# A graph layer with linear attention and a mixture of experts: the first four output tiles grown together, and 11 of 25 adjacency lots moved behind the projections

## The chip, the cores and the metric

The kernel runs on one core of one Trainium2 chip. The metric is the device time of one execution in microseconds (us), lower is better. The engines that matter are TensorE (PE, with its weight loads PEld), VectorE (DVE), ScalarE (ACT), GpSimd (POOL) and SyncE (SP), which issues nearly all DMAs.

## The reference

Cut to what matters; N = 1250 nodes, D = 512, 21250 edges, 8 heads of 64 with 32 slices, 8 experts of which 2 are taken.

```python
xn = layernorm(x)
support = xn @ gnn_w
gnn = segment_sum(support[dst] * edge_weight[:, None], src) + gnn_b   # edges are sorted by dst
mid = heads(xn @ W_in + b_in)
q, k, v = softmax(mid @ Wq, -1), softmax(mid @ Wk, -2), mid @ Wv
mix = merge(q @ (k.T @ v)) @ W_out + b_out
x = x + gnn + mix
h = layernorm(x)
pooled = sum(h * softmax(h @ attn_w + attn_b, axis=0), axis=0)
g = top2(softmax(pooled @ gate_w + gate_b)), made to sum to 1
y = x + sum over the 2 experts of g[e] * gelu(gelu(h @ w1[e] + b1[e]) @ w2[e] + b2[e])
```

## The kernel before

**Tiles.** The 1250 rows are T = 10 tiles of 128. Float32 products that must be exact are made of three fast ones: each operand is rounded by ScalarE (`_hi`) and VectorE subtracts to get the rest (`_lo`); hi*hi, hi*lo and lo*hi are added in a PSUM bank. So each rounded tile costs a ScalarE cast and a VectorE subtraction.

**The adjacency matrix** A (edge weights summed by the two ends of an edge) is made in 25 lots of ten blocks of five rows. For a lot VectorE builds one-hot tiles (`edge_tiles`, L1142, L1146, L1150), TensorE multiplies them (`adj_signal`, L571, 30 small matmuls), ScalarE drains the bank into one of three stage buffers (`groups`, L811), and SP writes the buffer to DRAM (L380). From there A is read back by tiles of 128 rows into `AT` (L388, L395): row tile k holds the rows of A that meet support tile k in the output product. Row tile k can be read once the lots with its rows have landed (`rows_read`). A row of A belongs to the node whose support is read, so a row tile is the stationary operand as the product wants it.

**The projections.** For each tile t TensorE turns xn (`turn_x`, L513), makes support (`project`, L588) and q and k (L616, L588), and turns the softmaxed q of two tiles before (`turn_q`, L579). VectorE and ScalarE drain: `round_x` (L841) and `rest_x` (L1077) make `x_t_hi` and `x_t_lo`, `softmax_q` (L1163), `rest_support` (L1170), `share_q` (L1176), `run_k` (L1187), `normalise`. `SLOTS` says in which of three places of a tile a lot is taken: none for tiles 0 to 2, three for each of tiles 3 to 9 (21 lots), and four in places behind the loop.

**k's chain.** The running maximum of k over rows is turned (`k_max_t`), reduced, spread (`k_max_b`), subtracted from k (L1228) and exponentiated (L902); W_v W_out is made meanwhile (L631). Then `kxn` = exp(k)^T xn (L644) with `k_sum`, `turn_kxn` (L664), `mid_t` (L702), `z` (L715).

**The output.** For output tile m TensorE runs 30 matmuls of `a_hi`, `a_lo` with `sup_hi`, `sup_lo` over the ten row tiles (L690 to L692) and six of q with z (L738 to L740). `round_a` and `rest_a` cast and subtract the 128 columns of A of that output tile, in all ten row tiles at once; so the first output tile waits for all of A. For each output tile VectorE adds x, normalises and scores (L1352 to L1369), ScalarE does square root (L941) and the exponential of a running pooling (L823, L828); TensorE turns the normalised tile (`turn_x2`, L723). Then follow the gate and the experts, which the change leaves alone.

**Order.** Every engine runs its list of instructions in the order written. Waits are on semaphores. A PSUM bank has a list of uses (`uses`): a use waits until the one before it is drained. Where the window of listed edges didn't hold all edges (`missing_i` not 0), a branch on TensorE, VectorE and SP builds A anew; with these inputs it isn't taken.

## Time and profile before

| | us |
|---|---|
| time, median of 3 runs | 338.15 |
| the three runs | 336.02, 338.15, 338.2 |
| the profiled execution | 333.73 |
| its span | 332.0 |
| TensorE busy in the span | 289.9 (87%) |
| VectorE busy | 231.5 (70%) |
| ScalarE busy | 142.6 (43%) |

The busy time of TensorE is that of its matmuls as recorded; they overlap each other, so the time that a product takes is read from start to start. "Idle before, releaser" is the time that an engine stood still before an instruction, and what it waited for.

### The profile page before, as it was taken

How to read it: one execution, taken by the hardware profiler on the slowest of the kernel's cores; microseconds unless marked ns; L12 is line 12 of the kernel's file. 1: busy time of each engine (PE TensorE's matmuls, PEld its weight loads, DVE VectorE, ACT ScalarE, POOL GpSimd, SP SyncE). 2: the span in 40 equal slices, each digit the busy share in tenths (PEclk: the TensorE clock that was granted, in tenths of full speed). 3: DMA queues.
4: the chain of work that ended last, by engine and by line, in shares of the span. 5: the costliest groups of instructions: out<-in, count | busy, mean ns of one | idle time of the engine just before them, and what ended most of it. 6: DMA issues, size and time to landing. Idle time of an engine off the chain costs nothing.

```text
span 332.0 us, 5437 instructions
## 1 busy us (share of the span) xinstructions
PE 289.9 (87%) x2091; PEld 227.9 (69%) x2091; DVE 231.5 (70%) x479; ACT 142.6 (43%) x253; POOL 14.2 (4%) x33
## 2 busy tenths in 40 slices
PE   0999959969999948998989999999995399999994
PEld 0887748857787825455848888888883278878882
DVE  4788999979999957913346777777776325535775
ACT  0533412434324334313232567777763148744432
POOL 5071000000000001000000000000000000000000
PEclk9999998999999978999999999999997569999998
DMA  7940002576999992849700000000000270000222
GB/s 240 377 137 23 0 0 50 80 150 118 151 114 155 123 152 35 209 88 288 289 0 2 0 0 3 0 0 3 0 0 0 74 244 0 2 0 32 96 98 87
DMA packets 43945, 28.37 MB, mean 85 GB/s; under 512 B 34644, under 2 KB 36079, under 8 KB 43919
## 3 DMA queue, kind: packets, MB, share of 16 engines
q1 hardware_dynamic: 42095, 26.45, 36.4%
q10 hardware_dynamic: 1344, 1.18, 1.2%
q0 software_dynamic: 480, 0.39, 0.5%
q8 instruction: 17, 0.28, 0.4%
q14 instruction: 9, 0.07, 0.1%
HBM read 19.20 MB, written 8.81 MB: 84 GB/s over the span
## 4 chain that ended last, share of the span: by engine, by line
PE 65%; DVE 16%; DMA 10%; ACT 3%; issue 2%; SPq 2%; DVEq 0%; ACTq 0%
PE bank L777 9%; DMA adjacency<-stage 8%; PE bank L800 8%; PE bank L690 7%; PE bank L692 7%; PE bank L691 7%; PE bank L644 5%; PE bank L588 4%; PE bank L571 3%; PE bank L535 2%; SPq L380 1%; PE bank L631 1%; DVE stats L1034 1%; DVE hot_space L1150 1%; PE bank L740 1%
## 5 line engine op out<-in xcount | busy, mean ns | idle before, releaser
L690 PE MATMUL bank<-sup_hi,a_hi 128*128 128x512 f32 x100 | 39.9, 399 | 0.5 <-DVE a_lo L1293 0.5
L692 PE MATMUL bank<-sup_hi,a_lo 128*128 128x512 f32 x100 | 39.1, 391 | 0.0
L691 PE MATMUL bank<-sup_lo,a_hi 128*128 128x512 f32 x100 | 38.9, 389 | 0.0
L811 ACT COPY stage<-bank 125x500 f32<-125x500 f32 x25 | 14.4, 577 | 44.5 <-PE bank L571 35.1
L571 PEld LDWEIGHTS bank<-hot_space 128*128 128x128 bf16 x750 | 21.5, 97 | 13.8 <-issue 13.6
L571 PE MATMUL bank<-hot_space 128*128 128x50 bf16 x750 | 23.5, 185 | 7.1 <-DVE hot_space L1150 7.0
L1150 DVE TENSOR_TENSOR hot_space<-hot_space,wgt_b 128x1500 bf16<-128x1500 bf16 x25 | 23.3, 933 | 0.0
L690 PEld LDWEIGHTS bank<-sup_hi,a_hi 128*128 128x128 f32 x100 | 18.8, 188 | 4.4 <-issue 0.9
L921 ACT CAST a_hi<-adj_space 128x1280 fp32r<-128x1280 f32 x9 | 11.4, 1267 | 24.4 <-PE bank L740 23.5
L692 PEld LDWEIGHTS bank<-sup_hi,a_lo 128*128 128x128 f32 x100 | 18.8, 188 | 4.0
L691 PEld LDWEIGHTS bank<-sup_lo,a_hi 128*128 128x128 f32 x100 | 18.8, 188 | 3.6
L1146 DVE TENSOR_TENSOR hot_space<-key_h,iota_h 128x1280 bf16<-128x1280 f16 x25 | 20.5, 818 | 0.0
L644 PE MATMUL bank<-xn,x_space 128*128 128x512 f32 x40 | 17.9, 599 | 1.6 <-ACT x_space L902 1.6
L1430 DVE TENSOR_TENSOR hid_lo<-hid,hid_hi 128x512 fp32r<-128x512 f32 (+1 forms) x12 | 7.2, 604 | 13.8 <-ACT hid_hi L978 13.7
L777 PE MATMUL bank<-x_hi,w_hi 128*128 128x512 f32 (+1 forms) x48 | 12.3, 381 | 4.8 <-ACT w_hi L960 4.8
L644 PEld LDWEIGHTS bank<-xn,x_space 128*128 128x128 f32 x40 | 7.4, 190 | 9.8 <-issue 9.8
L1293 DVE TENSOR_TENSOR a_lo<-adj_space,a_hi 128x1280 fp32r<-128x1280 f32 x9 | 13.4, 1492 | 0.5 <-DVE neg L1369 0.3
L877 ACT CAST sup_hi<-bank 128x512 fp32r<-128x512 f32 x10 | 5.9, 587 | 17.7 <-PE bank L588 17.7
L992 ACT ACTIVATE post<-pre 128x512 f32<-128x512 f32 x10 | 6.3, 632 | 15.4 <-DVEq L1460 15.4
L777 PEld LDWEIGHTS bank<-x_hi,w_hi 128*128 128x128 f32 x48 | 8.6, 199 | 6.2 <-issue 4.8
L800 PE MATMUL bank<-w_hi,hid_lo 128*128 128x512 f32 x40 | 12.6, 394 | 0.0
L1457 DVE TENSOR_TENSOR pre<-bank,e_b 128x512 f32<-128x512 f32 x10 | 6.9, 692 | 8.0 <-PE bank L800 8.0
(255 smaller groups left out, 646.2 us busy)
## 6 DMA issues: line engine op xcount, KB each, us to landing
adj_space<-adjacency SPq DMA_DIRECT2D x9, 625.0 KB, 7.3
adjacency<-stage SPq DMA_DIRECT2D x25, 218.8 KB
x_sb<-in_x SPq DMA_DIRECT2D x10, 256.0 KB, 8.1
out_y<-x_a SPq DMA_DIRECT2D x7, 256.0 KB
w_in_t<-in_w_in_turned ACTq DMA_DIRECT2D x1, 1024.0 KB, 8.3
adj_space<-in_L_gnn_weight SPq DMA_DIRECT2D x4, 256.0 KB, 7.5
adj_space<-in_L_mix_W_out SPq DMA_DIRECT2D x1, 1024.0 KB, 7.5
w_in_sb<-in_L_mix_W_in SPq DMA_DIRECT2D x1, 1024.0 KB, 7.8
```

The lines of the kernel that those rows point to most:

```text
L571: last = mm(pt(("adj", g))[:, SPAN * i:SPAN * (i + 1)], hot_row[:, g % RING, i], hot_col[:, g % RING, k, i], start=(k == 0), stop=(k == 2))
L588: last = mm(pt(use)[:], x_part[:, c, :], w_part[:, c, :], start=(first and i == c == 0), stop=(i == 2 and c == C - 1))
L644: last = mm(pt(("kxn", h))[:], k_sb[:, t, P * h:P * h + P], xn[:, t, :], start=(t == 0), stop=(t == T - 1))
L690: mm(pt(("out", m))[:], hi, sup_hi[:, k, :], start=(k == 0), stop=False)
L691: mm(pt(("out", m))[:], hi, sup_lo[:, k, :], start=False, stop=False)
L692: mm(pt(("out", m))[:], lo, sup_hi[:, k, :], start=False, stop=False)
L777: last = mm(pt(("hid", i))[:, 0:n1 - n0], w[:, e, half, c, :], x2[:, c, n0:n1], start=(w is w1_hi and x2 is x2_hi and c == 0), stop=(w is ...
L800: last = mm(pt(use)[:], a[:, HC * e + c, P * m:P * m + P], w[:, e, c, :], start=(e == 0 and a is hid_hi and w is w2_hi and c == 0), stop=( ...
L811: cp(out_ap, in_ap).then_inc(drained[turn[use][0]], 1)
L1146: tt(hot_row[:, slot].rearrange("p q (n two) -> p q n two", two=2), key_h[:, tiles].unsqueeze(2).to_broadcast([P, Q, P // 2, 2]), key_pair ...
L1150: tt(hot_col[:, slot].rearrange("p k q (n two) -> p k q n two", two=2), hot_place[:, g % 2].rearrange("p q (n two) -> p q n two", two=2).u ...
L1293: tt(a_lo[m % 2][:], AT[:, :, P * m:P * m + P], a_hi[m % 2][:].bitcast(F32), ALU.subtract).then_inc(S("a_lo"), 1)
```

## The change

It reorders the work in five places.

1. `SLOTS`: each of tiles 4 to 9 takes two lots, in its first and third place, tile 3 takes two in its second and third; 14 lots (`LOTS_BEFORE`) lie before the end of the projections. The other 11 have places of their own behind.
2. Output tiles 0 to 3 (G = 4) are grown together in four PSUM banks: `first_outs(k)` adds what row tile k gives to all four, 12 matmuls, as soon as that row tile is there. For this ScalarE and VectorE round 512 columns of one row tile (`round_rows`, `rest_rows`) in place of 128 columns of all. Row tile 0 comes before `kxn`; 1 to 9 come between `kxn`, the turned kxn, mid and z, and behind; the 11 lots lie among them. Output tiles 4 to 9 run as before.
3. SP reads row tiles 4 to 7 between the late lots, 8 and 9 behind the last. Row tile 6 waits for two row tiles to be used (its space held their rounded copies), row tile 7 for GpSimd to clear the pad, which waits for three.
4. The branch on missing edges comes right behind the 14th lot, and late reads take their DRAM matrix by a register (`both[whole]`).
5. ScalarE drains k's half of the bank before support; W_v W_out is spread around k's chain; the q parts of output tiles 0 to 3 come behind all row tiles; banks of `covered`, `k_sum`, `kxn`, `kxn_t`, `mid_t`, `z` move; the count of missing edges comes one place later; the turned x2 tiles come one or more tiles later.

```diff
-    SLOTS = [0, 0, 0] * 3 + [1, 1, 1] * (T - 3) + [1, 1, 1, 1, 0, 0]
+    SLOTS = [0, 0, 0] * 3 + [0, 1, 1] + [1, 0, 1] * (T - 4) + [1] * 11
+    LOTS_BEFORE = sum(SLOTS[:3 * T])
+    G = 4
...
-            at = lambda k: max(last(k) // (RB * Q) + 2, sum(SLOTS[:3 * T]) if k >= FREE else 0)
-            return [k for k in range(T) if at(k) == g]
-        EARLY = [k for g in range(NG) for k in rows_read(g)]
+            return [k for k in range(T) if last(k) // (RB * Q) + 2 == g]
+        READ_EARLY = [k for g in range(LOTS_BEFORE) for k in rows_read(g)]
+        READ_LATE = [k for k in range(T) if not any(k in rows_read(g) for g in range(NG))]
...
+        ROW_SLOT = [0, 1, 2, 3, 4, 5, 6, 3, 5, 6]
...
-            for g in range(NG):
-                wait_drained(sp, ("adj", g))
-                for a, b in STAGE_PARTS:
-                    sp.dma_start(adj_blocks[g * Q:g * Q + Q, a:b].rearrange("b q l -> q b l"),
-                                 stage[a:b, g % 3]).then_inc(S(f"adj_out{g % 3}"), 16)
-                for k in rows_read(g):
-                    if k == FREE:
-                        wait_filled(sp, ("qk", T - 1))
-                    for i in range(3):
-                        if g - 2 - i >= 0:
-                            sp.wait_ge(S(f"adj_out{i}"), 32 * ((g - 2 - i) // 3 + 1))
-                    sp.dma_start(AT[:, k, 0:N], adj[P * k:P * (k + 1), :]).then_inc(S(f"adj_in{k}"), 16)
-            sp.dma_start(w_in_sb[:], w_in.rearrange("(c p) n -> p c n", p=P)).then_inc(S("w_in_in"), 16)
-            for i in range(3):
-                sp.wait_ge(S(f"adj_out{i}"), 32 * ((NG + 2 - i) // 3))
-            sp.wait_ge(S("at_pad"), 2)
-            for k in range(len(EARLY), T):
-                rows = min(P, N - P * k)
-                sp.dma_start(AT[0:rows, k, 0:N], adj[P * k:P * k + rows, :]).then_inc(S(f"adj_in{k}"), 16)
+            def send_lots(lots, source):
+                for g in lots:
+                    wait_drained(sp, ("adj", g))
+                    for a, b in STAGE_PARTS:
+                        sp.dma_start(adj_blocks[g * Q:g * Q + Q, a:b].rearrange("b q l -> q b l"),
+                                     stage[a:b, g % 3]).then_inc(S(f"adj_out{g % 3}"), 16)
+                    for k in rows_read(g):
+                        if k == FREE:
+                            sp.wait_ge(S("rows_done"), 2)
+                        if k > FREE:
+                            sp.wait_ge(S("at_pad"), 2)
+                        for i in range(3):
+                            if g - 2 - i >= 0:
+                                sp.wait_ge(S(f"adj_out{i}"), 32 * ((g - 2 - i) // 3 + 1))
+                        sp.dma_start(AT[:, k, 0:N], source(k, P)).then_inc(S(f"adj_in{k}"), 16)
+            send_lots(range(LOTS_BEFORE), lambda k, rows: adj[P * k:P * k + rows, :])
...
+                for k in READ_EARLY:
                     sp.wait_ge(S(f"adj_in{k}"), 16)
-                    sp.dma_start(AT[:, k, :], far[P * k:P * (k + 1), :]).then_inc(S("adj_again"), 16)
-                sp.wait_ge(S("adj_again"), 16 * T)
+                    sp.dma_start(AT[:, k, 0:N], far[P * k:P * (k + 1), :]).then_inc(S("adj_again"), 16)
+                sp.wait_ge(S("adj_again"), 16 * len(READ_EARLY))
             with sp.Else():
                 sp.nop()
             sp.sem_inc(S("rows_whole"), 1)
+            wait_filled(sp, ("support", T - 1))
+            sp.dma_start(w_in_sb[:], w_in.rearrange("(c p) n -> p c n", p=P)).then_inc(S("w_in_in"), 16)
+            whole = sp.value_load(missing_i[0:1, 1:2], min_val=0, max_val=1)
+            of_whole = lambda k, rows: both[bass.ds(whole, 1)][:, P * k:P * k + rows, :].rearrange("o r n -> (o r) n")
+            send_lots(range(LOTS_BEFORE, NG), of_whole)
+            for k in READ_LATE:
+                rows = min(P, N - P * k)
+                lots = (P * k + rows - 1) // (RB * Q) + 1
+                for i in range(3):
+                    sp.wait_ge(S(f"adj_out{i}"), 32 * ((lots + 2 - i) // 3))
+                sp.dma_start(AT[0:rows, k, 0:N], of_whole(k, rows)).then_inc(S(f"adj_in{k}"), 16)
...
+            pool.wait_ge(S("rows_done"), 3)
...
+            def product_vo(p):
...
+            pe.wait_ge(S("w_out_in"), 16)
+            product_vo(0)
+            turn_q(T - 2)
+            product_vo(1)
...
+            product_vo(2)
+            product_vo(3)
...
+            def first_outs(k):
+                pe.wait_ge(S("rows_lo"), k + 1)
+                wait_drained(pe, ("support", k))
+                hi, lo = rows_hi[ROW_SLOT[k]], rows_lo[ROW_SLOT[k]]
+                for m in range(G):
+                    if k == 0:
+                        wait_free(pe, ("out", m))
+                    cols = slice(P * m, P * m + P)
+                    mm(pt(("out", m))[:], hi[:, cols], sup_hi[:, k, :], start=(k == 0), stop=False)
+                    mm(pt(("out", m))[:], hi[:, cols], sup_lo[:, k, :], start=False, stop=False)
+                    last = mm(pt(("out", m))[:], lo[:, cols], sup_hi[:, k, :], start=False, stop=False)
+                last.then_inc(S("rows_done"), 1)
+            first_outs(0)
+            LOTS_IN = {(0, 3): 0, (0, 7): 1, (1, 1): 2, (1, 4): 3, (1, 7): 4, (1, 9): 5}
...
+            first_outs(1)
+            adj_signal(slot_groups(3 * T + 6))
...
             turn_kxn(1)
-            def out_rows(m, ks):
-                for k in ks:
-                    if m == 0:
-                        pe.wait_ge(S("a_lo"), k + 1)
-                        wait_drained(pe, ("support", k))
-                    hi, lo = a_hi[m % 2][:, k, :], a_lo[m % 2][:, k, :]
-                    mm(pt(("out", m))[:], hi, sup_hi[:, k, :], start=(k == 0), stop=False)
-                    mm(pt(("out", m))[:], hi, sup_lo[:, k, :], start=False, stop=False)
-                    mm(pt(("out", m))[:], lo, sup_hi[:, k, :], start=False, stop=False)
-            wait_free(pe, ("out", 0))
+            first_outs(2)
+            adj_signal(slot_groups(3 * T + 7))
...
-            out_rows(0, range(T))
+            adj_signal(slot_groups(3 * T + 8))
+            first_outs(3)
...
+            adj_signal(slot_groups(3 * T + 9))
+            first_outs(4)
+            adj_signal(slot_groups(3 * T + 10))
+            for k in range(5, T):
+                first_outs(k)
...
+            TURNS = {G: [0], G + 1: [1, 2], G + 2: [3, 4], G + 3: [5], G + 4: [6]}
...
+            for t in range(T):
+                groups(3 * t)
+                if t + 1 < T:
+                    round_x(t + 1)
+                if t >= 1:
+                    ease_qk(t - 1)
+                    exp_q(t - 1)
+                wait_filled(act, ("support", t))
+                cp(sup_hi[:, t, :], pt(("support", t))[:]).then_inc(S("sup_hi"), 1)
+                groups(3 * t + 1)
+                groups(3 * t + 2)
...
+            ease_qk(T - 1)
+            drain_vo(0)
+            drain_q_t(T - 2)
+            drain_vo(1)
+            exp_q(T - 1)
...
+                if k >= 7:
+                    act.wait_ge(S("rows_done"), {7: 4, 8: 6, 9: 7}[k])
+                act.wait_ge(S(f"adj_in{k}"), 16)
+                cp(rows_hi[ROW_SLOT[k]][:], AT[:, k, 0:G * P]).then_inc(S("rows_hi"), 1)
...
+            round_rows(0)
+            drain_vo(2)
+            drain_vo(3)
...
+            round_rows(1)
             for h in range(2):
-                for k in range(2):
-                    groups(3 * T + 2 + 2 * h + k)
+                for k in (0, 1) if h == 0 else (2, 3, 4, 5):
...
+            groups(3 * T + 6)
+            round_rows(3)
+            groups(3 * T + 7)
+            round_rows(4)
             round_q(0)
-            round_a(1)
             round_q(1)
+            groups(3 * T + 8)
+            round_rows(5)
+            round_rows(6)
...
+            groups(3 * T + 9)
+            groups(3 * T + 10)
+            for k in range(7, T):
+                round_rows(k)
+            round_a(G)
+            round_q(2)
+            round_q(3)
+            ROUNDED = {0: [G + 1], 2: [G + 2], G: [G + 3], G + 1: [G + 4], G + 2: [G + 5]}
+            ROUNDED_Q = {0: [G], 1: [G + 1], 2: [G + 2], G: [G + 3], G + 1: [G + 4], G + 2: [G + 5]}
+            DRAINED = {2: [0], G: [1, 2], G + 1: [3, 4], G + 2: [5], G + 3: [6]}
...
+                if t == 5:
+                    count_missing()
+                edge_tiles(slot_groups(3 * t + 2))
+            rest_support(T - 1)
+            share_q(T - 2)
+            run_k(T - 2)
+            softmax_q(T - 1)
...
+            def rest_rows(k):
+                v.wait_ge(S("rows_hi"), k + 1)
+                tt(rows_lo[ROW_SLOT[k]][:], AT[:, k, 0:G * P], rows_hi[ROW_SLOT[k]][:].bitcast(F32), ALU.subtract
+                   ).then_inc(S("rows_lo"), 1)
...
+            rest_rows(0)
...
+            share_q(T - 1)
+            edge_tiles(slot_groups(3 * T))
+            edge_tiles(slot_groups(3 * T + 1))
...
+            edge_tiles(slot_groups(3 * T + 2))
+            rest_rows(1)
...
+            edge_tiles(slot_groups(3 * T + 3))
+            rest_rows(2)
+            for k in (4, 5, 6):
+                edge_tiles(slot_groups(3 * T + k))
...
+            edge_tiles(slot_groups(3 * T + 7))
+            rest_rows(3)
+            edge_tiles(slot_groups(3 * T + 8))
...
+            rest_rows(4)
+            rest_q(0)
+            rest_q(1)
+            edge_tiles(slot_groups(3 * T + 9))
+            rest_rows(5)
+            for h in range(2):
+                v.wait_ge(S("z_hi"), h + 1)
+                tt(z_lo[h][:], pt(("z", h))[:], z_hi[:, h, :].bitcast(F32), ALU.subtract
+                   ).then_inc(drained[turn[("z", h)][0]], 1)
+            edge_tiles(slot_groups(3 * T + 10))
+            for k in range(6, T):
+                rest_rows(k)
+            rest_a(G)
+            rest_q(2)
+            rest_q(3)
...
+            RESTS = {0: [G + 1], 2: [G + 2], G: [G + 3], G + 1: [G + 4], G + 2: [G + 5]}
+            RESTS_Q = {0: [G], 1: [G + 1], 2: [G + 2], G: [G + 3], G + 1: [G + 4], G + 2: [G + 5]}
+            TURNED = {2: [0], G: [1, 2], G + 1: [3, 4], G + 2: [5], G + 3: [6], G + 4: [7, 8]}
```

## Rows read from the trace of the kernel before

**Rows 1.** Windows of two stretches: us, busy (count) per engine, granted clock, DMA.

```profile
173.40:251.30 77.90, 77.83 (x358) 64.24 (x359) 56.19 (x122) 48.55 (x66) 0.00 (x0) 1.00 0.00 1
...
115.00:133.40 18.40, 12.12 (x119) 7.52 (x118) 12.54 (x26) 8.19 (x18) 1.49 (x2) 0.81 0.68 93
```

**Rows 2.** Waits of TensorE, 47 to 174 us: total us, times, longest.

```profile
PE bank L571 <- DVE hot_space L1150: 7.0, 5, 2.7
PE bank L579 <- DVE q_buf L1178: 6.0, 3, 4.0
PE bank L644 <- ACT x_space L902: 1.6, 1, 1.6
PE bank L702 <- DVE x_space L1282: 1.3, 1, 1.3
PE bank L738 <- DVE z_lo L1340: 0.7, 1, 0.7
PE bank L690 <- DVE a_lo L1293: 0.5, 1, 0.5
PE bank L664 <- ACT x_space L909: 0.3, 1, 0.3
```

**Rows 3.** Timeline, TensorE, the first turned q: start, duration, idle before.

```profile
46.70 0.41 PE L579 MATMUL bank<-ident,q_buf 128*128 128x128 f32 x2 [1.34 <-DVE q_buf L1178]
```

**Rows 4.** The chain of work: start, us of it, what.

```profile
49.27 1.41 PE bank L571 x30
...
51.60 3.27 PE bank L588 x12
54.87 0.77 PE bank L571 x30
...
59.48 0.26 PE bank L579 x2
...
60.97 2.78 PE bank L588 x12
...
68.37 0.26 PE bank L579 x2
...
97.43 9.29 DMA adjacency<-stage
...
123.65 0.66 PE bank L579 x2
...
125.04 4.79 PE bank L631 x8
...
167.15 3.45 PE bank L715 x8
```

**Rows 5.** Timeline of one projected tile, VectorE and ScalarE.

```profile
90.66 0.42 DVE L1163 TENSOR_REDUCE q_red<-bank 128x8 f32<-128x256 f32 x1
...
92.06 0.41 DVE L1142 TENSOR_TENSOR hot_space<-place_h,iota_h 128x500 bf16<-128x500 f16 x1
92.38 0.59 ACT L841 CAST x_t_hi<-bank 128x512 fp32r<-128x512 f32 x1
...
93.97 0.69 DVE L1077 TENSOR_TENSOR x_t_lo<-bank,x_t_hi 128x512 fp32r<-128x512 f32 x1
...
100.41 0.42 DVE L1163 TENSOR_REDUCE q_red<-bank 128x8 f32<-128x256 f32 x1
```

**Rows 6.** Timeline, the last lot's drain and the last two reads.

```profile
143.92 0.57 ACT L811 COPY stage<-bank 125x500 f32<-125x500 f32 x1 [4.56 <-PE bank L571]
...
149.75 0.80 SPq L395 DMA_DIRECT2D adj_space<-adjacency  x2
```

**Rows 7.** Reads of row tiles, issue to landing: L395, then L388.

```profile
DMA to landing us min/median/max: 7.6/7.6/7.6
...
DMA to landing us min/median/max: 5.2/6.9/9.7
```

**Rows 8.** Timeline, ScalarE, a table load in the output tiles.

```profile
220.33 1.28 ACT L823 ACT_TABLE_LOAD   x1
```

More of the change, by code:

```diff
@@ L42, in build @@
     NG = NB // Q
-    IW = 160
+    IW = 250
     EP = 125
@@ new lines, in _ @@
+            for t in range(T):
+                groups(3 * t)
+                if t + 1 < T:
+                    round_x(t + 1)
[6 more added lines that the diff above has]
+                groups(3 * t + 2)
+                if t == 0:
+                    for k in range(3, T):
+                        root(k)
+                if t >= 2:
+                    drain_q_t(t - 2)
```

389 lines of the change are left out of this document (191 added, 198 removed).

## The prediction

> **What bounds the kernel now.** I read the span in stretches first. From 173.4 us to 251.3 us, where nine of the ten output tiles are made, TensorE is busy 77.83 of 77.90 us at full clock [rows 1]: nothing can be won there, and only lost. The change acts between 47 us, where the first lot of the adjacency matrix is multiplied, and 173.4 us. So I read next who kept TensorE waiting in that stretch [rows 2]: 17.4 us in seven places. 7.0 us are waits for a lot's one-hot tiles from VectorE. 6.0 us are waits for a softmaxed q tile, 4.0 us of that in one piece behind the last projection: ScalarE sat in line for the DMA of an earlier lot to free a stage buffer, and q's exponential was queued behind it. The rest belongs to k's chain (1.6), kxn turned (0.3 and 1.3), z (0.7) and the second output tile (0.5). Last I read the chain of work for pieces that took longer than the same piece elsewhere [rows 4], which is time at the lower clock: from 115 to 133.4 us the granted clock averages 0.81 [rows 1], so part of it ran at 1.2 GHz instead of 2.4.
>
> The change removes no TensorE work: the same 25 lots, projections and output products run, in another order. So I count lost TensorE time before and after, not work.
>
> **What can go.** Waits: 17.4 less the 1.3 of q's first tile [rows 3], which the change doesn't touch: 16.1. Low clock, from [rows 4]: the first lot took 1.41 against 0.77 (0.64), the projection behind it 3.27 against 2.78 (0.49), W_v W_out 4.79 where eight instructions of the same form took 3.45 for z (1.34), three pairs of transposes 0.66 against 0.26 (1.2): together 3.7. Sum 19.8 us. Each came behind a wait that the new order means to remove.
>
> **What is lost after, part by part.**
>
> *Two lots for each projected tile instead of three.* A tile with three lots and no wait takes TensorE 8.89 us (59.48 to 68.37), a lot 0.77 [rows 4], so it needs 8.12 with two. VectorE's round is 9.75 us (90.66 to 100.41) and a lot costs it 1.91 (92.06 to 93.97) [rows 5]; without one it has 7.84 of work. But the middle lot stood between sup_lo and x_t_lo and hid a chain: from the end of the first lot's tiles (90.66), the lot's product, the turned x, the drain of the lot and the cast on ScalarE end at 92.97, 2.31 us later, while VectorE now arrives after 1.40. It stalls 0.9 there, its round is 8.8, and TensorE loses 0.7 in each of five tiles: 3.4 us. Ends: 0 (TensorE-bound) and 8.2, if the round stays 9.75. In the first tile the lots are asked for faster than VectorE makes them: between the lots it has 2.6 of other work (93.97 to 100.41 less two lots) and 1.91 against TensorE's 3.9, then 1.91 against 1.0: 0.7 and 0.9, with 0.4 of hops 2.0; ends 0 and 3.6. The count of missing edges, moved one place down, now follows the product it waits for.
>
> *k's chain.* TensorE has W_v W_out (3.45 at full clock) and the first row tile of outputs (twelve matmuls, 2.78 as in a projection [rows 4]) to do while VectorE and ScalarE take maximum, subtraction and exponential. I take 0; if the cover fails, the old 1.6 or even the 4.0 comes back [rows 2]. ScalarE's cast of the first row tile waits for SP's branch on missing edges, and two drains and k's exponentials are queued behind it; SP reaches the branch behind lot 13, with fourteen lots sent instead of twenty-five, so I charge nothing, 1.3 at most (the wait that came behind TensorE's own branch [rows 2]). The branch moves on TensorE, VectorE and SP; on SP the W_in load and lots 14 on are behind it, and W_in is not wanted for some 35 us.
>
> *Eleven lots among kxn, row tiles, mid and z.* TensorE meets a lot about every 4 us; VectorE needs 1.91, plus the sum over k (before the third), the turned kxn (before lot 21) and z_lo (before lot 24). Followed in order I find waits of 0.2, 0.5 and 0.2: 0.9, ends 0 and 4. GpSimd's clearing of the pad now waits for three row tiles; row 7's read waits for that and has 15 us of room.
>
> *The last two row tiles.* This is the new wait. Lots 23 and 24 are separated by one row tile only, then four row tiles (5 to 8) lie between lot 24 and row tile 9. Count from lot 24's start. Row tiles 5 to 7 end 0.8 + 3 x 2.75 = 9.0 later. Lot 23 was drained 2.1 before; a lot's write landed 5.2 after its drain (drain ending 144.49, the read that waits for it issued 149.75 [rows 6]), so row tile 8 is asked for at 3.1, lands 7.6 after issue [rows 7], needs a cast of 0.59 and a subtraction of 0.69 [rows 5] and hops: 12.1. TensorE waits 3.1 and ends the tile at 14.8. Lot 24 is drained at 1.6, landed at 6.8, row tile 9 read at 14.4, ready at 15.8: 1.0 more. Together 4.1. Ends: 0, if the reads land in their best 5.2 and the writes faster, and 10.4, with a write of 9.29 [rows 4] and a read of 9.7 [rows 7]. Those are loaded times, and here few transfers are left, so I stay near 5.2 and 7.6.
>
> The Trainium skill speaks against that wait: "DMA: Bandwidth & Descriptors", in "Anatomy of one DMA", puts a transfer at about 2.0 us plus its bytes at 436 GB/s, by which the last row tile's 478 KB would be an estimate of 3.1 us. By that the 4.1 fall away and the result would be 4.1 us lower. This trace has 7.6 for that transfer, and I go by it.
>
> *The output tiles 4 to 9.* Their products are the same, but four tiles now end within 6 us and VectorE and ScalarE must catch up. VectorE's round is 6.2 us busy (56.19 over nine tiles [rows 1]) and, with a whole table load of 1.28 [rows 8] waited for, 7.5: take 6.85, against TensorE's 8.66 (77.90 over nine). Output tile 7's a_lo comes behind tiles 0 to 4. These begin 1.6 after the last row tile; five rounds less two a_lo (1.7 each at 0.69 for 512 columns [rows 5]) and four x2_lo (0.7 each), which they don't carry, end at 29.7. TensorE wants it behind four q parts (1.4 each) and three tiles, at 32.1 with the turned tiles. So 2.4 of room and nothing lost. At the end VectorE leaves tile 8 some 0.5 late: 0.5, ends -0.5 and 1.5.
>
> **Sum.** Lost after: 2.0 + 3.4 + 0 + 0.9 + 4.1 = 10.4, and 0.5 at the end. Gain 19.8 - 10.4 - 0.5 = 8.9 us. The profiled execution took 333.73 us (span 332.0 and 1.7 around it): 324.8. The three timed runs lie at 336.02 to 338.2, so the profile was a quick one; on their median the same 8.9 give 338.15 - 8.9 = 329.2 us.
>
> **Rivals.**
> *Nothing waits for the last rows.* If the DMAs, now quiet, land in their best times, and TensorE sets the projection round, 4.1 + 3.4 come back: 321.7. For it: the 5.2 in [rows 7]. Against: both reads of this size late in the kernel took 7.6.
> *The last rows come loaded.* Write 9.29, read 9.7: 6.3 more, 335.5. For it: aw_b and the second read of x follow on the same queue. Against: they follow, and the lot traffic is over.
> *The clock falls.* Waits of 2 and 5 us were followed by the low-clock pieces of [rows 4]; two waits of 4.1 in sum before 5 us of products could double those: about 3 us, 332. For it: the wait at 49.27 was only 2.2 us. The Trainium skill has it as a rule, "TensorE: Matmul & The Clock Gate", section "HAM oscillation": bursts of matmuls between DMA waits run at half clock. The trace agrees in those two places.
> *The change doesn't relieve the projections.* VectorE's stall grows until the round is 9.75 again, and the lots only move: 4.8 more, 334.0. Against: ScalarE has slack there.
> *Slower: the catch-up becomes the bound.* ScalarE changes tables twice a tile, 1.28 each [rows 8]. In the trace each load runs ahead of the wait. If they fell behind it, the round would grow by 2.6 to 9.4: five tiles up to output tile 7 make 12.8 less the room of 2.4 = 10.4, two more 0.7 each, and the end 1.5 late: 13.3 lost, 342.5. It decides from a round above 8.66. For it: four tiles at once, where the old order had one. Against: the loads of before.
>
> **How the numbers follow.** Forecast 0.58, quick rows 0.14, loaded rows 0.10, clock 0.06, no relief 0.06, catch-up 0.06. The forecast's own bounds reach about 4 us to either side; with the quick rows and the loaded rows the range is 321 to 335.5. About 1% is what timing this kernel can tell from no change, so faster ends at 334.8. That takes forecast, quick rows, clock, no relief for the most part, less a tenth of the first for mishaps: 0.82; within 1%: loaded rows, part of no relief: 0.12; slower: 0.06.
>
> **What would show it.** TensorE's waits for one-hot tiles in 47 to 108 us fall from 7.0 to about 5; the 4.0 behind the last projection and the 1.6 before kxn are gone, and W_v W_out takes about 3.5. The last projection ends near 108 instead of 117. TensorE waits for rows_lo of row tiles 8 and 9, some 3 and 1 us, between 172 and 180, and the last output tile's products end near 241 instead of 251. The prediction is wrong if the rows' wait is above 8 us, if TensorE waits for a_lo in output tiles 6 to 9, or if VectorE's round in the projections stays above 9.3.

## The result and the profile after

| | median us | lowest to highest | runs |
|---|---|---|---|
| before, beside the runs of after | 337.08 | 334.21 to 338.2 | 4 |
| after | 320.0 | 319.05 to 322.97 | 4 |

The ratio is 0.9515 (95% interval 0.9469 to 0.9561): 17.1 us faster between the medians, where 8.9 were forecast; the time lies 1.0 us below the range. The profiled execution took 320.94 us (span 319.2), so between the two profiled executions it is 12.8. A ratio is taken over the executions that lie within 1.5% of the quickest of their kernel, a median over all of them.

TensorE's waits from 47 to 180 us after the change, which answer to [rows 2] (total us, times, longest):

```profile
PE bank L602 <- DVE hot_space L1255: 4.6, 8, 0.7
PE bank L654 <- issue: 1.0, 1, 1.0
PE bank L691 <- DVE rows_lo L1363: 0.9, 1, 0.9
PE bank L544 <- DVE xn L1144: 0.2, 1, 0.2
```

17.4 us in seven places have become 6.7 in four. All waits for the later q tiles, for k's chain, for the turned kxn and for z are gone. New are 1.0 us of TensorE's own sequencer at the branch on missing edges, and 0.9 for row tile 8.

The stretches, which answer to [rows 1] (us, then busy time and count of TensorE, its weight loads, VectorE, ScalarE and GpSimd, granted clock, DMA share, GB/s):

```profile
47.00:108.00 61.00, 56.80 (x625) 46.07 (x625) 54.96 (x116) 20.61 (x47) 0.00 (x0) 1.00 0.61 89
108.00:117.00 9.00, 8.00 (x43) 4.82 (x39) 5.41 (x11) 6.17 (x12) 0.00 (x0) 1.00 0.73 162
117.00:164.00 47.00, 46.48 (x453) 30.97 (x452) 35.90 (x59) 13.49 (x25) 1.49 (x2) 1.00 0.77 115
164.00:180.00 16.00, 15.09 (x92) 12.14 (x88) 4.50 (x7) 5.40 (x8) 0.60 (x3) 1.00 0.68 203
180.00:238.50 58.50, 58.50 (x275) 48.14 (x273) 49.74 (x116) 42.63 (x61) 0.00 (x0) 1.00 0.05 19
```

The granted clock is 1.00 (2.4 GHz) in every one; the 0.81 of [rows 1] is gone, and the output tiles lose nothing.

Row tile 8, which answers to [rows 6, 7]: SP issues its read (the first line spans the two issues, of row tiles 8 and 9), ScalarE casts it when it has landed, TensorE goes on behind VectorE's subtraction; row tile 9's cast follows (start, duration, idle before):

```profile
167.42 4.01 SPq L442 DMA_DIRECT2D adj_space<-adjacency  x2
...
172.51 0.62 ACT L973 CAST rows_hi<-adj_space 128x512 fp32r<-128x512 f32 x1 [6.59 <-DMA adj_space<-adjacency]
...
173.91 0.50 PE L691 MATMUL bank<-sup_hi,rows_hi 128*128 128x512 f32 x1 [0.91 <-DVE rows_lo L1363]
...
175.34 0.62 ACT L973 CAST rows_hi<-adj_space 128x512 fp32r<-128x512 f32 x1 [2.21 <-DMA adj_space<-adjacency]
```

The read landed about 5.0 us after its issue; [rows 7] has 7.6.

To compare executions I cut each trace at five marks on TensorE's timeline (the first turned q of [rows 3]; the last projection; kxn's first product; the last output tile's products; the experts' first product) and took starts and ends of those rows. "Again" are second profiled executions of the same two kernels, from the runs below.

| stretch, us | before | before again | after | after again |
|---|---|---|---|---|
| start to first turned q | 46.70 | 46.62 | 46.23 | 46.42 |
| to the end of the projections (21 or 14 lots) | 70.59 | 71.74 | 61.36 | 61.35 |
| to kxn | 16.12 | 20.91 | 9.41 | 9.51 |
| to the last output tile's end | 117.88 | 117.85 | 121.67 | 121.79 |
| to the experts' first product | 14.13 | 14.33 | 15.14 | 14.99 |
| experts' products | 61.64 | 60.51 | 60.46 | 60.50 |
| sum behind the first turned q | 280.36 | 285.34 | 268.04 | 268.14 |

The gain behind the first turned q is 12.3 us against the first execution of before and 17.3 against the second. The two executions of after agree within 0.1. Those of before differ by 5.0, and the two stretches that are longer are the projections (1.2) and from there to kxn (4.8); the experts' products, which no run changes, took 1.1 less. They take 60.5 to 61.8 in all profiled executions, so about one microsecond of a sum behind the mark is theirs and tells nothing of an edit.

### The profile page after: what moved, and what is told of

The parts are those of the page before. It is cut to its first block, busy times and chain, and to the rows that moved or that the text cites. A ratio compares the mean times of both kernels' runs of the same rounds, so it can differ in the third digit from the quotient of the medians.

```text
span 319.2 us, 5449 instructions
## 1 busy us (share of the span) xinstructions
PE 284.9 (89%) x2091; PEld 224.4 (70%) x2091; DVE 231.3 (72%) x477; ACT 142.1 (45%) x250; POOL 14.5 (5%) x33
## 4 chain that ended last, share of the span: by engine, by line
PE 62%; DVE 24%; ACT 5%; issue 4%; DMA 3%; SPq 1%; DVEq 0%; ACTq 0%
PE bank L769 11%; PE bank L833 9%; PE bank L856 8%; PE bank L704 6%; PE bank L602 5%; PE bank L619 3%; DVE hot_space L1255 3%; PE bank L566 2%; DVE hot_space L1251 2%; PE bank L691 2%; PE bank L692 2%; PE bank L693 2%; DVE x_t_lo L1181 2%; DMA adj_space<-adjacency 2%; DVE xn L1144 2%
## 5 line engine op out<-in xcount | busy, mean ns | idle before, releaser
L769 PE MATMUL bank<-sup_hi,a_hi 128*128 128x512 f32 x60 | 23.9, 398 | 0.0
L769 PE MATMUL bank<-sup_hi,a_lo 128*128 128x512 f32 x60 | 23.4, 391 | 0.0
L769 PE MATMUL bank<-sup_lo,a_hi 128*128 128x512 f32 x60 | 23.4, 390 | 0.0
L691 PE MATMUL bank<-sup_hi,rows_hi 128*128 128x512 f32 x40 | 16.4, 410 | 0.9 <-DVE rows_lo L1363 0.9
L833 PE MATMUL bank<-x_hi,w_hi 128*128 128x512 f32 (+1 forms) x48 | 12.3, 380 | 5.2 <-ACT w_hi L1064 5.2
L692 PE MATMUL bank<-sup_lo,rows_hi 128*128 128x512 f32 x40 | 15.6, 391 | 0.0
L693 PE MATMUL bank<-sup_hi,rows_lo 128*128 128x512 f32 x40 | 15.6, 391 | 0.0
L1363 DVE TENSOR_TENSOR rows_lo<-adj_space,rows_hi 128x512 fp32r<-128x512 f32 x10 | 6.9, 689 | 10.4 <-ACT rows_hi L973 10.3
L769 PEld LDWEIGHTS bank<-sup_hi,a_lo 128*128 128x128 f32 x60 | 11.3, 188 | 2.4
L769 PEld LDWEIGHTS bank<-sup_lo,a_hi 128*128 128x128 f32 x60 | 11.3, 188 | 2.3
L769 PEld LDWEIGHTS bank<-sup_hi,a_hi 128*128 128x128 f32 x60 | 11.3, 188 | 2.2
```

Source lines behind the costliest of these rows:

```text
L691: mm(pt(("out", m))[:], hi[:, cols], sup_hi[:, k, :], start=(k == 0), stop=False)
L692: mm(pt(("out", m))[:], hi[:, cols], sup_lo[:, k, :], start=False, stop=False)
L693: last = mm(pt(("out", m))[:], lo[:, cols], sup_hi[:, k, :], start=False, stop=False)
L769: mm(pt(("out", m))[:], a[:, k, :], sup[:, k, :], start=(k == 0 and i == 0), stop=False)
L833: last = mm(pt(("hid", i))[:, 0:n1 - n0], w[:, e, half, c, :], x2[:, c, n0:n1], start=(w is w1_hi and x2 is x2_hi and c == 0), stop=(w is ...
```

## The experiments

Two suspects came out of this: the size of the wait for the last rows, and the way from the profiled execution to the median. "Behind the mark" below means the sum behind the first turned q, 268.1 for the changed kernel; "to kxn" is the third stretch.

**The changed kernel again.** No edit.

> The changed kernel once more, unchanged. The forecast for it was 329.2 us, the measured median 320.0. Between the two profiled executions lie 12.8 us (333.73 and 320.94), between the two medians 17.1 (337.08 and 320.0). Theory: the executions of both kernels scatter over some 4 us, the profiled one of the kernel before fell low in its own scatter, and a second set of runs gives a median between 319.5 and 323, with a gain over the kernel before of 13 to 17 us. Rival: the slower runs of the kernel before contain clock losses that the change removes; then the kernel before keeps its distance of 3 to 4 us between its quickest run and its median, and the changed kernel's runs lie within 1.5 us of each other.

320.11 us (318.75 to 321.32), on a chip where the kernel before took 331.68 (328.94 to 332.98): ratio 0.9655 [0.9573, 0.9736], a gain of 11.6. The changed kernel repeated itself to 0.1 us, the kernel before came out 5.4 us quicker than in the first set. The theory had the median and missed the gain; the rival had the changed kernel's runs within 1.5 us of each other, and they spread over 2.6. It is the kernel before whose time moves, between sets of runs (5.4) more than within one (4.0).

**The kernel before again.** No edit.

> The kernel before once more, unchanged, for its scatter. Its first set of runs had a median of 337.08 us (334.21 to 338.2), the set beside the last experiments 331.68 (328.94 to 332.98, the shorter ones at a granted clock of 0.957, the longer at 0.944 to 0.948), while the changed kernel gave 320.0 and 320.1 beside them. Theory: the kernel before has places that go one way or the other from execution to execution, waits of TensorE with a fall of the clock behind them between 47 and 134 us, and the changed kernel has none; then this execution's profile differs from the first one's (span 332.0) mainly in those stretches, and its median lies between 329 and 338. Rival: the whole span stretches evenly (each stretch by 1 to 2 per cent), as a slower memory or clock would do; then the changed kernel should have scattered as far.

336.24 us, beside 336.7 for the other runs of it (0.9986 [0.9953, 1.002]). Its profiled execution was a long one (span 336.9), and the table above shows where: to kxn. TensorE's waits from 47 to 174 us there:

```profile
PE bank L579 <- DVE q_buf L1178: 8.1, 2, 7.4
PE bank L571 <- DVE hot_space L1150: 6.6, 5, 2.7
PE bank L644 <- ACT x_space L902: 1.6, 1, 1.6
PE bank L571 <- ACT stage L811: 1.4, 2, 1.2
```

The piece behind the last projection, 4.0 us in [rows 2], is 7.4 here, and two lots wait for a bank that ScalarE had not drained (1.4): 4.8 more together, of the 5.9 by which the two stretches are longer. What ScalarE waited for, from 47 to 174 us, in the first execution of before:

```profile
ACT stage L811 <- DMA adjacency<-stage: 9.4, 5, 3.5
```

in the second:

```profile
ACT stage L811 <- DMA adjacency<-stage: 26.9, 11, 4.8
```

and in the changed kernel, where no drain waits for a lot's DMA any more:

```profile
ACT stage L867 <- PE bank L602: 56.1, 25, 4.0
ACT sup_hi L947 <- PE bank L619: 10.6, 7, 1.6
```

So theory, not rival, for these two: they differ mainly in one place, 4.0 us in one and 7.4 in the other, and the profile that the forecast was made from had the smaller price. It is not the only such place. The run with W_in sent earlier, below, has the instructions of the kernel before up to lot 22. Its projections took 74.3 us (70.6 and 71.7 here), at a mean granted clock of 0.93 over them (0.98 in both here), and its wait for q behind them was 6.3. The changed kernel's projections took 61.3 to 61.4 us in each of the five profiled executions with its `SLOTS`.

**ScalarE's order alone**, in the kernel before, at the last projected tile (t is T - 1).

```diff
 cp(sup_hi[:, t, :], ...)
+drain k and exponentiate q, tiles T - 2 and T - 1
 groups(3 * t + 1)
 groups(3 * t + 2)
-drain k and exponentiate q, tile T - 2 (tile T - 1 one pass later)
 drain the turned q, tile T - 3 (the others later)
```

> The kernel before with one thing moved on ScalarE: in the last projected tile the drains of k and the exponentials of q for tiles 8 and 9 stand ahead of the last two lots' drains instead of behind them. In two executions of the kernel before these two drains waited for a stage buffer, that is for the DMA of an earlier lot, until 119.8 us (span 332.0) and until 124.7 us (span 336.9), and TensorE's wait for q's tile behind the last projection was 4.0 and 7.4 us. Theory: that queue on ScalarE is what the kernel before loses there and what makes its executions differ, and the first profile showed it at its smallest; then the wait for q's tile falls below 1 us, k's chain starts that much sooner, and the time falls by 4 to 8 us, more on a chip where the kernel before takes 336 to 338 than where it takes 329 to 333. Rival: the buffers are late whatever ScalarE does first, the lots behind wait in their place (TensorE for the bank of a lot, or the row tiles for the last lots), and less than 1.5 us is gained.

335.11 us, 0.9 faster (0.9954 [0.9919, 0.9989]): the rival's number, though not by its way. TensorE's wait behind the projections now reads

```profile
125.47 0.69 PE L579 MATMUL bank<-ident,q_buf 128*128 128x128 f32 x2 [5.95 <-ACT q_t L896]
```

It waits for the drain of the turned q tile 7, which I had left behind the lots' drains. So the wait moved to the next instruction in ScalarE's line.

**The whole of that order.**

```diff
 drain k and exponentiate q, tiles T - 2 and T - 1
+drain the turned q, tiles T - 3 to T - 1
 groups(3 * t + 1)
 groups(3 * t + 2)
-drain the turned q, tiles T - 3 to T - 1 (two of them later)
```

> The kernel before with the last two lots' drains on ScalarE put behind all that TensorE wants from ScalarE at the end of the projections: the drains of k and q's exponentials of tiles 8 and 9, and the drains of the turned q tiles 7, 8 and 9. The run that moved only the first of these gained 0.9 us, and its trace shows TensorE waiting 6.0 us for the drain of the turned q tile 7, which was still behind the lots. Theory (ScalarE's line for stage buffers): from the last projection's end to kxn it was 16.1, 20.9, 18.2 and 18.2 us in four executions; now it is 11 to 14 in any, and the time falls by 3 to 7 us. Rival (late buffers cost the same wherever they stand): the stage stays above 15 us, because W_v W_out's drains or the next lots wait instead, and less than 1.5 us is gained.

334.05 us, 2.3 below the 336.37 of the kernel before beside it. The ratio, 0.9856 [0.9785, 0.9926] or 4.8 us, as the theory has it, rests on two of the four executions (332.42 and 330.35; the other two took 335.68, which is the profiled one, and 336.78), so the size of the gain is not settled. To kxn the profiled one took 15.35 us, above the theory's 11 to 14; behind the mark it took 282.1, between the 280.4 and 285.3 of the kernel before. TensorE's waits, 47 to 174 us:

```profile
PE bank L579 <- DVE q_buf L1186: 3.5, 3, 1.3
PE bank L644 <- ACT x_space L910: 2.6, 1, 2.6
PE bank L571 <- ACT stage L811: 1.5, 2, 0.8
```

The long wait for q is gone: none is above 1.3. Part of it came back, as 2.6 us for k's exponential (1.6 before) and 1.5 for lots' banks. So the order is a cause of that wait, and late buffers are one too.

**The load alone**, in the kernel before: no row reads among the lots.

```diff
-at = lambda k: max(last(k) // (RB * Q) + 2, sum(SLOTS[:3 * T]) if k >= FREE else 0)
+at = lambda k: max(last(k) // (RB * Q) + 2, sum(SLOTS[:3 * T]) if k >= FREE else 20)
```

> The kernel before with the reads of rows 0 to 5 (625 KB each), which SP sends between the lots of the projections, all sent behind lot 20, the last of the projections. Theory (the queue): the lots' own writes get slow because those reads share their queue, whose engines were busy 83 to 92 per cent of 47 to 117 us; without them ScalarE's waits for stage buffers (9.4 and 26.9 us in two executions) fall below 3 us before lot 20, the wait for q's tile falls from 4.0 to 7.4 us to below 1.5, and the time falls by 3 to 6 us, unless the late lots, now behind 3.7 MB of reads, give 1 to 3 us of it back. Rival (ScalarE's order, or the writes themselves): buffers are as late as before, or the wait for q stays above 3 us, and the time within 1.5 us.

332.82 us, ratio 0.9872 [0.9834, 0.991], 4.3 us. Behind the mark the profiled execution took 283.2, again between the two of the kernel before, so its trace does not show where the gain lies. The buffers were still waited for, and so was q: ScalarE from 47 to 126 us, then TensorE from 47 to 174, then the stretch itself:

```profile
ACT stage L811 <- DMA adjacency<-stage: 7.1, 4, 3.2
```

```profile
PE bank L579 <- DVE q_buf L1178: 4.5, 2, 3.8
PE bank L571 <- DVE hot_space L1150: 3.4, 2, 2.7
PE bank L702 <- DMA w_in_sb<-in_L_mix_W_in: 2.7, 1, 2.7
```

```profile
47.00:117.00 70.00, 64.21 (x824) 52.75 (x821) 64.21 (x128) 24.43 (x54) 0.00 (x0) 0.96 0.84 72
```

Between theory and rival again. The 16 DMA engines are as busy at 72 GB/s (0.84) as with the reads (0.83 at 113 GB/s in the first execution of before), and SP sends nothing but lots in that stretch, so the lots' writes alone keep them so; the place sits at its small price here, and W_in, now behind the late reads, takes 2.7 us back. How often it would reach the high price without the reads one profile cannot say.

**ScalarE's old order in the changed kernel.**

```diff
-if t >= 1: ease_qk(t - 1); exp_q(t - 1)
 cp(sup_hi[:, t, :], ...)
 groups(3 * t + 1)
 groups(3 * t + 2)
+if t >= 1: ease_qk(t - 1); exp_q(t - 1)
```

> The changed kernel with ScalarE's old order in the projections: k's drain and q's exponential behind the cast of the support rows and behind the tile's lots. Theory: with 14 lots instead of 21 in the projections no lot's drain waits for a stage buffer any more (in the changed kernel ScalarE waited for that 0 us, in two executions of the kernel before 9.4 and 26.9), so the order costs nothing: within 1 us of the 320.1. Rival: the order is what took the q waits away; undone, waits for q's tile of 3 us or more are back.

322.83 us (320.0 and 320.1 without the edit, in other sets of runs), and 273.7 behind the mark: 5.6 us longer, 4.4 of them to kxn (13.77 against 9.41). I expected nothing, and the rival is nearer, though its 3 us of waiting for q are 1.4. TensorE's waits from 47 to 180 us that are new or larger:

```profile
PE bank L691 <- DVE rows_lo L1363: 2.1, 2, 1.5
PE bank L610 <- DVE q_buf L1283: 1.4, 1, 1.4
PE bank L663 <- DVE k_run L1292: 1.1, 1, 1.1
PE bank L654 <- issue: 1.0, 1, 1.0
```

```profile
110.20:116.00 5.80, 4.81 (x11) 2.85 (x11) 2.75 (x6) 2.10 (x5) 0.00 (x0) 0.71 0.61 184
```

2.5 us of waits come first (q, k's maximum), with the branch's 1.0 close behind, and then TensorE is granted 0.71 for 5.8 us. ScalarE waited for no stage buffer here: the drain of lot 13, a lot that TensorE multiplies behind the last projection, is enough to hold q's exponential and k's drain up. The prediction gave this reordering no price of its own.

**The queue ahead of the last rows**, in the changed kernel.

```diff
 send_lots(range(LOTS_BEFORE, NG), of_whole)
+sp.wait for mid_t; read of x_b (768 KB)
 for k in READ_LATE: ...
-read of x_b behind them
```

> The changed kernel with the last piece of the second read of x (768 KB) sent ahead of the reads of row tiles 8 and 9 on the same queue, instead of behind them. In the changed kernel row tile 8 (625 KB) landed 5.0 us after its issue with nothing large ahead of it, in the kernel before 7.6 us with the 1 MB read of W_in 4.3 us ahead of it. Theory: a read waits for the bytes ahead of it on its queue; then row tile 8 lands 6.5 to 8 us after its issue, is issued about 1.2 us later, TensorE waits 3 to 4.5 us for rows_lo of row tile 8 instead of 0.9, and the time is 2 to 3.5 us longer. Rival: in the kernel before it was the two row reads issued together that shared the engines; then row tile 8 still lands 5 us after its issue and only the 1.2 us of later issue are added: a wait of about 2 us and 1 us more time.

325.33 us (323.28 to 327.66), 5.2 above the changed kernel beside it, and 273.7 behind the mark: 5.6 longer.

```profile
164.85 3.30 SPq L444 DMA_DIRECT2D adj_space<-adjacency  x2
...
173.41 0.62 ACT L973 CAST rows_hi<-adj_space 128x512 fp32r<-128x512 f32 x1 [10.67 <-DMA adj_space<-adjacency]
...
174.81 0.80 PE L691 MATMUL bank<-sup_hi,rows_hi 128*128 128x512 f32 x1 [5.00 <-DVE rows_lo L1363]
...
175.41 0.63 PE L692 MATMUL bank<-sup_lo,rows_hi 128*128 128x512 f32 x1
```

Landing takes 8.5 us instead of 5.0, TensorE waits 5.0 instead of 0.9, and the products behind that wait take 0.63 instead of 0.39 each until 178 us. The granted clock from 174.8 to 178.0 us is 0.52, nearly all of it the lower level of 1.2 GHz. So the prediction's rival "the clock falls" is real, at a wait of 5.0. The Trainium skill, "TensorE: Matmul & The Clock Gate", section "HAM oscillation", has matmuls between DMA waits run at half clock, and this run agrees with its 0.52.

**The queue emptied, in the kernel before.**

```diff
+if g == NG - 3: read of W_in
 wait_drained(sp, ("adj", g))
 ...
-read of W_in behind the last lot
```

> The kernel before with its 1 MB read of W_in sent ahead of lot 22 instead of behind lot 24, so that nothing large is ahead of the reads of row tiles 8 and 9. Theory (bytes ahead on the queue): the 625 KB of row tile 8 land 4.9 to 5.5 us after their issue instead of 7.6, as in the changed kernel. Rival: the two row reads issued together share the engines, and it stays at 7 to 8. Either way those rows are wanted later than they land, so the time stays within 2 us of the kernel before.

336.09 us, ratio 0.9998 [0.9961, 1.0035]. The rows were asked for and cast at

```profile
153.90 0.80 SPq L397 DMA_DIRECT2D adj_space<-adjacency  x2
...
158.13 0.30 ACT L919 CAST a_hi<-adj_space 128x128 fp32r<-128x128 f32 x1 [0.46 <-DMA adj_space<-adjacency]
```

4.2 us for the 625 KB that took 7.6 with W_in ahead of them. Both runs say the same: 3.4 of the 7.6 us of [rows 7] were W_in's, not the read's. The two row reads are issued together here too, so the rival is out.

**Two of the lots alone**, in the kernel before: 19 in the projections and six behind.

```diff
-SLOTS = [0, 0, 0] * 3 + [1, 1, 1] * (T - 3) + [1, 1, 1, 1, 0, 0]
+SLOTS = [0, 0, 0] * 3 + [0, 1, 1] + [1, 0, 1] + [1, 1, 1] * (T - 5) + [1] * 6
```

> The kernel before with 19 lots in the projections and six behind (in its six places there) instead of 21 and four: the moved lots alone, without the four tiles grown together. Theory: what the change gains comes from the two together, since only row tiles of products between the lots hide their making; the two lots taken out save their place in the first two projected tiles (2 to 4 us of waits for one-hot tiles), the two put behind wait 1 to 2 us each for VectorE behind k's chain: the time within 3 us of the kernel before, and the wait for q's tile behind the last projection still there. Rival: fewer lots in the projections are what counts; then two of eleven moved lots give 2/11 or more of the 12 us, and the two first tiles most of the 7.0 us of waits for one-hot tiles: 4 us or more faster.

343.38 us, 1.0196 [1.0137, 1.0255]: slower than either theory allowed, from a cause that neither named.

```profile
PE bank L579 <- DVE q_buf L1178: 6.8, 2, 6.1
PE bank L702 <- DMA w_in_sb<-in_L_mix_W_in: 6.6, 1, 6.6
```

SP sends W_in behind the last lot, and the lots now come later. So the same with W_in ahead of those six:

```diff
+if g == sum(SLOTS[:3 * T]): read of W_in
 wait_drained(sp, ("adj", g))
 ...
-read of W_in behind the last lot
```

> The kernel before with 19 lots in the projections and six behind, as in the run that took 343.4 us, but with the read of W_in ahead of the six lots behind the projections instead of behind the last. In that run TensorE waited 6.6 us for W_in, which stood behind the moved lots on SP's queue. Theory: that wait was the whole of the loss; without it the time returns to that of the kernel before within 2 us, as the two lots moved save waits in front and cost them behind. Rival: with W_in out of the way the moved lots show a gain of 3 us or more.

337.31 us, 1.0028 [0.9994, 1.0062]: no change, as the theory had it. Two moved lots show no gain by themselves, and are harmless only with W_in ahead of them, as the changed kernel has it. What nine more would do alone was not tried.

**k's chain uncovered**, in the changed kernel.

```diff
-first_outs(0)
 for h in range(2): ... kxn, half h ...
     if h == 0:
+        first_outs(0)
         turn_q(T - 1)
```

> The changed kernel with the first row tile's twelve products taken out of the gap of k's chain and put behind the first half of kxn. Theory: that row tile is what hides the subtraction and exponential of k; without it TensorE waits 2.2 us for the first part of the exponential (from the end of the spread maximum at about 114.05 to 116.3), 0.4 more for lot 14, and the time grows by 2 to 3 us, or 1 less if the later lots, then 2.78 us better covered, give something back; a fall of the clock behind that wait would add 1 to 2. Rival: the four products of W_v W_out alone are cover enough, the wait is below 0.5 us and the time stays within 1 us.

322.2 us, 2.1 above the changed kernel beside it; behind the mark 272.4, 4.3 longer, of which some 3.4 lie ahead of the last output tile's end and most of the rest in the experts' products.

```profile
112.85 3.67 PE L703 MATMUL bank<-xn,x_space 128*128 128x512 f32 x8 [2.01 <-ACT x_space L1001]
```

The wait is 2.0 where 2.2 was expected, 0.4 more for lot 14, and the rest at the late rows (1.4 for 0.9) and in small gaps. The eight products behind it took 3.67 us, 3.59 in the changed kernel, at a granted clock of 1.00: no fall of the clock here. The first row tile is what hides k's chain, as the prediction had it.

**The middle place.**

```diff
-SLOTS = [0, 0, 0] * 3 + [0, 1, 1] + [1, 0, 1] * (T - 4) + [1] * 11
+SLOTS = [0, 0, 0] * 3 + [0, 1, 1] + [1, 1, 0] * (T - 4) + [1] * 11
```

> The changed kernel with the two lots of output tiles 4 to 9 in the first and the middle place of the projections instead of the first and the last. Theory (as in the forecast): the missing middle lot bares the chain of the turned x, VectorE stalls 0.9 us in each round and its round is 8.8 us; with a lot there again the round falls to TensorE's own 8.12 to 8.3, and five to six tiles give back 2.5 to 4 us: about 317 where the changed kernel has 320. Rival: VectorE's round is set by its work and not by that chain, the round stays at 8.8 and the time within 1 us. Third case: q's exponential then stands behind two lots on ScalarE, a wait for a q tile comes back, and the time is 1 to 2 us longer.

315.87 us (315.22 to 319.71), 0.9571 [0.9474, 0.9668] beside 331.68 and 4.2 below the changed kernel's 320.11; behind the mark 266.0, 2.1 less, and 3.1 less up to the last output tile's end. VectorE's round in the changed kernel, from one q reduction to the next, with the stall before x_t_lo:

```profile
83.70 0.42 DVE L1268 TENSOR_REDUCE q_red<-bank 128x8 f32<-128x256 f32 x1
...
86.03 0.69 DVE L1181 TENSOR_TENSOR x_t_lo<-bank,x_t_hi 128x512 fp32r<-128x512 f32 x1 [0.86 <-ACT x_t_hi L897]
...
92.48 0.42 DVE L1268 TENSOR_REDUCE q_red<-bank 128x8 f32<-128x256 f32 x1
```

and with the middle lot:

```profile
86.52 0.42 DVE L1268 TENSOR_REDUCE q_red<-bank 128x8 f32<-128x256 f32 x1
...
89.83 0.68 DVE L1181 TENSOR_TENSOR x_t_lo<-bank,x_t_hi 128x512 fp32r<-128x512 f32 x1
...
94.62 0.42 DVE L1268 TENSOR_REDUCE q_red<-bank 128x8 f32<-128x256 f32 x1 [0.84 <-PE bank L619]
```

8.78 against 8.10, and now VectorE waits for TensorE.

**The end, and a better kernel.** The low part of x2 tile 8 behind tile 9's score:

```diff
-TURNED = {2: [0], G: [1, 2], G + 1: [3, 4], G + 2: [5], G + 3: [6], G + 4: [7, 8]}
+TURNED = {2: [0], G: [1, 2], G + 1: [3, 4], G + 2: [5], G + 3: [6], G + 4: [7], T - 1: [T - 2]}
```

> The changed kernel with the lots in the first and the middle place (315.9 us before), and with the low part of x2 tile 8 taken on VectorE behind tile 9's score instead of ahead of tile 9's residual addition. Theory: that step of 0.64 us is what makes tile 9's addition start 0.8 us behind its products; 0.6 less at the end, about 315.2. Rival: ScalarE's cast or its table load sets that chain; no change.

315.52 us, 0.9395 [0.9332, 0.9457]; behind the mark 265.1, 0.9 less than without, of which 0.8 is in the experts' products and so not the edit's. From the last output tile to the experts it is 14.53 instead of 15.04: 0.5 of the 0.6 expected. Then lots 23 and 24 one place sooner on all three engines:

```diff
 first_outs(3)
+adj_signal(slot_groups(3 * T + 9))
 ...  products of z
-adj_signal(slot_groups(3 * T + 9))
+adj_signal(slot_groups(3 * T + 10))
 first_outs(4)
-adj_signal(slot_groups(3 * T + 10))
```

> The changed kernel with the lots in the first and middle place and x2 tile 8 later (315.5 us), and lot 23 multiplied ahead of z and lot 24 ahead of the fifth row tile instead of one place later each, their one-hot tiles made in VectorE's wait for mid. Theory: row tile 8 is asked for some 3 us sooner and TensorE's 1.0 us of waiting for it goes: 314.5. Rival: the lots then wait for VectorE, or z comes later behind them, and it stays at 315.5 or more.

314.18 us (312.53 to 318.02), 0.9319 [0.9263, 0.9374], behind the mark 264.0, and 1.7 less from kxn to the last output tile's end; no wait for rows_lo is left. It beats both kernels (the changed one had 0.9515 with an interval that ends at 0.9469); against the step before it the 1.3 us between medians are within what the runs vary.

## Why the prediction was wrong

**Where it held.** The last projection ends at 107.6 (near 108 predicted), VectorE's stall is 0.86 (0.9) and its round 8.78 (8.8), the waits for one-hot tiles up to 108 us are 4.2 (about 5), those behind the last projection and ahead of kxn are gone, the low clock is gone, the output tiles lose nothing and end at 238.7 (near 241), and the eleven lots cost 0.4 (0.9). The first row tile does hide k's chain, and the missing middle lot does bare the chain of the turned x, as two runs show. TensorE waits for rows of tile 8, the place predicted.

**The term of the sum that was mis-sized** is "the last two row tiles": 4.1 us, measured 0.9. SP asked for row tile 8 at 3.6 us behind lot 24's start, against 3.1; but it landed in 5.0, not 7.6, and row tile 9 was never late. I took [rows 7] for what such a read takes (its 7.6 is that of row tile 8; the view has no landing for the 478 KB of row tile 9) and did not look at what SP had sent 4.3 us before it, the megabyte of W_in, which the change itself moves away. The rival "nothing waits for the last rows" had that half right, and the other half (the stall goes too) wrong, so that its 321.7 lies close to the measured 320.0 is luck. The Trainium skill's "DMA: Bandwidth & Descriptors", in "Anatomy of one DMA", fits transfers that GpSimd issues; carried over to the 625 KB that SP reads it would be an estimate of 3.5 us. Measured are 4.2 and 5.0 with little ahead, 7.6 and 8.5 with a transfer ahead, so that number was nearer than my row.

The other terms: the first projected tile and the two-lot tiles together 4.2 against 5.4; the branch on TensorE, which the sum put at nothing, 1.0; the end 1.0 against 0.5. With these, lost after is 4.2 + 1.0 + 0.4 + 0.9 + 1.0 = 7.5, and 19.8 - 7.5 = 12.3, which is what the table shows behind the mark. That the two agree to the tenth is partly luck: the experts' products, not in the sum, took 1.2 less, so as much was lost in gaps that I did not follow.

**The step that failed on the way to the median** is the last sentence of the sum, which carried the 8.9 unchanged from a quick profile to the median, and in it "what can go", which took the prices of that one profile for the kernel's. I saw that the profile was quick and did not ask which of its waits made it so. The wait for a softmaxed q tile behind the last projection was among them, and it was one to be removed: 4.0 us there, 7.4 in the second profiled execution and 6.3 in the run with W_in earlier, where the projections, too, took 3.7 more. So the slower the execution of before, the more the change gains, 12.3 us behind the mark against the first and 17.3 against the second. The account of the 9.2 us: 12.8 less 8.9 is 3.9 on the profiles, 0.5 of it ahead of the mark; 17.1 less 12.8 is 4.3 between the profiles and the medians; and 1.1 is the median of before, 337.08 over four runs where the forecast started from 338.15 (9.3 with the rounding). That the 4.3 are these waits is argued from the second profile, not shown, as the other executions of that set left no trace.

**Its reason was also half told.** The prediction has ScalarE "in line for the DMA of an earlier lot". In the kernel before, order alone and load alone each make the runs shorter, by 2.3 to 4.8 us and by 4.3, but neither clears the place; and in the changed kernel the old order costs 4.4 to kxn with no buffer waited for. So the order, the early W_in (6 us between the two runs with six late lots) and the first row tile of the four output tiles are each shown to matter. The share of the eleven moved lots, and a split of the 17 us among all of them, are not; and why the kernel before took 329 to 333 on one chip and 334 to 339 on others stays open, as no trace of it was taken on the first.

## What to carry over

A wait that ends with a DMA has no one price: profile the kernel before twice, and where the executions differ, size what the change removes there by both. A transfer's time to landing belongs to its place in the queue, so before using it in another order, list what the same queue sent just ahead. And where an engine's line is to blame, list everything behind the blocked instruction: what is left behind it takes the wait over.

## What the runs showed of the hardware beside this

The start differs between profiled executions by 3 to 4 us, though no edit touches it: the first turned q comes at 46.2 to 46.9 in some and at 42.7 to 43.5 in the others, with runs of both kernels on either side. At one place the same 32 products are 1.64 times as long; in the profile of the changed kernel

```profile
15.98 6.31 PE L566 MATMUL bank<-two_qk,w_in_t 128*128 128x128 f32 x32
```

and with the middle lot

```profile
15.28 3.84 PE L566 MATMUL bank<-two_qk,w_in_t 128*128 128x128 f32 x32
```

though the granted clock reads 1.00 from 15 to 20 us in both. What sets it was not tried. It may be part of the 3 to 4 us by which runs of one kernel differ, and it is the reason for comparing behind the mark.

The length of one wait did not tell whether the clock would fall: behind 5.0 us of waiting it fell (0.52, the queue ahead of the last rows), behind 2.0 us it did not (1.00, k's chain uncovered), behind 2.2 us in the kernel before it did (0.72 from 49 to 55 us), and so it did behind 1.4, 1.1 and 1.0 us close together (0.71, ScalarE's old order).
